# Attention scores on 128 rows: even and odd heads' keys in two zero-filled operands, with loads and weight remainders moved

### What does this kernel compute?

```python
q = (x @ Wq + bq).reshape(1, 1024, 16, 16); kv = (ctx @ Wkv + bkv).reshape(1, 1024, 2, 16, 16)
q, k, v = fq_sym(q / 4, -1), fq_sym(k, -1), fq_sym(v, 2)     # round to -127..127 times a scale
attn = softmax(einsum('bhqd,bhkd->bhqk', q, k))              # 16 heads, 1024 x 1024 each
attn = fq_unsigned(attn, -1)                                 # round to 0..255 times the row's maximum
x = x + einsum('bhqk,bhkd->bhqd', attn, v) @ Wp + bp
```

### What was edited?

The transposed keys exist twice. `kT[0]` keeps the rows of the even heads and has zeros in rows 64 to 127; `kT[1]` the other way round. Every score matmul contracts all 128 rows. GpSimd makes the two: it clears half of `kT[1]`, copies the odd heads' rows into the other half, then clears them in `kT[0]`. The query weights' load is issued before the key transposes. The fourth layer's loads wait until the third layer's normalised input is transposed, since their raw buffers now lie over `xn`. GpSimd's bias addition and weight remainders wait for the rounded queries. `e1`, `e1raw` and `e2raw` get other addresses.

```diff
-        kT = place("B", "kT", [P, HEADS // 2, T], BF16)
+        kT = [place("B", "kT0", [P, HEADS // 2, T], BF16), place("O", "kT1", [P, HEADS // 2, T], BF16)]
...
             sp.wait_ge(S["kv_plain"], 8)
+            load(wqraw[:, :, :], wq.rearrange("(k p) n -> p k n", p=P), "wq_in")
+            load(bqb[:, :], row(bq, D), "wq_in")
             sp.wait_ge(S["k_ready"], 3)
             for t in range(NT):
-                sp.dma_start_transpose(kT[:, :, t * P:(t + 1) * P],
+                sp.dma_start_transpose(kT[0][:, :, t * P:(t + 1) * P],
                                        wide[:, t, :, :].rearrange("p h w -> p (h w)")).then_inc(S["k_turned"], 16)
 
             sp.wait_ge(S["residual"], 2)
-            load(wqraw[:, :, :], wq.rearrange("(k p) n -> p k n", p=P), "wq_in")
-            load(bqb[:, :], row(bq, D), "wq_in")
+            sp.wait_ge(S["drained"], drained(FIRST[("norm", 2, 3)]))
             load(wpraw[:, :, :], wp.rearrange("(k p) n -> p k n", p=P), "moe_in")
...
-            pool.wait_ge(S["residual"], 2)
             pool.wait_ge(S["k_ready"], 3)
+            pool.wait_ge(S["v_round"], 2)
+            pool.memset(kT[1][0:SLOT, :, :], 0.0).then_inc(S["k_split"], 1)
+            pool.wait_ge(S["k_turned"], 16 * NT)
+            pool.wait_ge(S["k_split"], 1)
+            pool.tensor_copy(kT[1][SLOT:P, :, :], kT[0][SLOT:P, :, :]).then_inc(S["k_split"], 1)
+            pool.wait_ge(S["k_split"], 2)
+            pool.memset(kT[0][SLOT:P, :, :], 0.0).then_inc(S["k_split"], 1)
+            pool.wait_ge(S["k_split"], 3)
             pool.wait_ge(S["wq_high"], 1)
             pool.tensor_tensor(wql[:, :, :], wqraw[:, :, :], plain(wqh[:, :, :]), ALU.subtract).then_inc(S["wq_low"], 1)
 
-
+            pool.wait_ge(S["q_ready"], 2)
             pool.wait_ge(S["norm_ready"], 12)
...
-            pe.wait_ge(S["k_turned"], 16 * NT)
+            pe.wait_ge(S["k_split"], 3)
             for g in range(STEPS):
                 h, t = g // NT, g % NT
-                rows = slice(SLOT * (h % 2), SLOT * (h % 2) + 3 * HD)
...
-                    mm = pe.matmul(slot(g)[:, b * HALF:(b + 1) * HALF], qT[rows, h // 2, t * P:(t + 1) * P],
-                                   kT[rows, h // 2, b * HALF:(b + 1) * HALF], start=True, stop=True)
+                    mm = pe.matmul(slot(g)[:, b * HALF:(b + 1) * HALF], qT[:, h // 2, t * P:(t + 1) * P],
+                                   kT[h % 2][:, h // 2, b * HALF:(b + 1) * HALF], start=True, stop=True)
```

More of the change, by code:

```diff
@@ L174, in build @@
         X = place("", "X", [P, NT, D], FP32)
+        at["R"] = at[""]
         xn = place("", "xn", [P, NT, D], FP32)
@@ L222, in build @@
         dst = [place("A", f"dst{n}", [P, HALF], FP32R) for n in range(2)]
+        at["O"] = at["K"]
         kraw = place("K", "kraw", [P, NT, D], FP32)
@@ L230, in build @@
         at["B"] = base
-        kT = place("B", "kT", [P, HEADS // 2, T], BF16)
+        kT = [place("B", "kT0", [P, HEADS // 2, T], BF16), place("O", "kT1", [P, HEADS // 2, T], BF16)]
+        wqraw = place("B", "wqraw", [P, NK, D], FP32)
+        wqh = place("B", "wqh", [P, NK, D], FP32R)
+        wql = place("B", "wql", [P, NK, D], FP32R)
+        bqb = place("B", "bqb", [P, D], FP32)
         at["P"] = at["B"]
@@ L249, in build @@
         at["C"] = base + 54 * 1024
[L250 to L253, removed]
+        wpraw = place("R", "wpraw", [P, NK, D], FP32)
+        swraw = place("R", "swraw", [P, NK, 2, HID], FP32)
+        s2raw = place("R", "s2raw", [P, D], FP32)
+        wgraw = place("R", "wgraw", [P, NK, NE], FP32)
+        wdraw = place("R", "wdraw", [P, NK, 2 * LAT], FP32)
+        wuraw = place("R", "wuraw", [P, D], FP32)
+        assert at["R"] <= at["H"]
+        e1 = place("C", "e1", [P, NE, 2, HID], FP32R)
+        e1raw = place("C", "e1raw", [P, NE, 2, HID], FP32)
+        assert at["C"] <= at["O"] - NT * D * 8
+        at["C"] = at["O"]
         wph = place("C", "wph", [P, NK, D], FP32R)
         wpl = place("C", "wpl", [P, NK, D], FP32R)
-        bqb = place("C", "bqb", [P, D], FP32)
         bpb = place("C", "bpb", [P, D], FP32)
-        swraw = place("C", "swraw", [P, NK, 2, HID], FP32)
         swh = place("C", "swh", [P, NK, 2, HID], FP32R)
         swl = place("C", "swl", [P, NK, 2, HID], FP32R)
-        s2raw = place("C", "s2raw", [P, D], FP32)
         s2h = place("C", "s2h", [P, D], FP32R)
         s2l = place("C", "s2l", [P, D], FP32R)
-        wgraw = place("C", "wgraw", [P, NK, NE], FP32)
         wgs = place("C", "wgs", [P, NK, 2, NE], FP32R)
         wgh, wgl = wgs[:, :, 0, :], wgs[:, :, 1, :]
-        wdraw = place("C", "wdraw", [P, NK, 2 * LAT], FP32)
         wdh = place("C", "wdh", [P, NK, 2 * LAT], FP32R)
         wdl = place("C", "wdl", [P, NK, 2 * LAT], FP32R)
-        wuraw = place("C", "wuraw", [P, D], FP32)
         wuh = place("C", "wuh", [P, D], FP32R)
@@ L273, in build @@
         biasb = place("C", "biasb", [P, NE], FP32)
-        e1 = place("C", "e1", [P, NE, 2, HID], FP32R)
         e2 = place("C", "e2", [P, NE, 2, LAT], FP32R)
-        e1raw = place("C", "e1raw", [P, NE, 2, HID], FP32)
-        e2raw = place("C", "e2raw", [P, NE, LAT], FP32)
+        e2raw = place("G", "e2raw", [P, NE, LAT], FP32)
         at["D"] = base
@@ L315, in build @@
             "kv_plain", "k_biased", "k_scales", "k_steps", "k_ready", "v_round", "wkv_high", "wkv_low",
-            "wq_high", "wq_low", "bp_added", "q_ready", "k_turned", "q_turned0", "q_turned1",
+            "wq_high", "wq_low", "bp_added", "q_ready", "k_turned", "k_split", "q_turned0", "q_turned1",
             "scored", "reduced", "maxed", "exped", "landed0", "landed1", "landed2", "unpacked", "mix_done", "head_out",
```

### What did one profiled run look like?

How to read it: one execution, slowest core, us unless ns; L and a number is a source line. 1 busy time by engine, 2 the same in 40 slices (tenths; PEclk the granted TensorE clock), 3 DMA queues, 4 the chain that set the end, 5 groups by cost and what they waited for, 6 DMA issues and landing times.

```text
span 510.5 us, 7374 instructions
## 1 busy us (share of the span) xinstructions
PE 416.1 (82%) x2556; PEld 257.0 (50%) x2556; DVE 400.5 (78%) x555; ACT 318.5 (62%) x523; POOL 241.1 (47%) x270
## 2 busy tenths in 40 slices
PE   1677889597999947069999999999999669899985
PEld 1566778586878837012222323322222458566664
DVE  5799998638683377979988989999898376599994
ACT  3545552551222236069988989999888734799971
POOL 1756652402530004814555555655555730299980
PEclk9989999977999998555555555555555577999998
DMA  8711000000008019778788867778886600244432
GB/s 291 310 35 49 1 1 1 0 0 2 0 1 157 9 44 214 138 147 138 137 142 150 135 134 151 145 138 141 150 135 134 104 0 2 88 165 150 143 121 82
DMA packets 130693, 52.15 MB, mean 102 GB/s; under 512 B 119120, under 2 KB 127184, under 8 KB 130016
## 3 DMA queue, kind: packets, MB, share of 16 engines
q1 hardware_dynamic: 130656, 51.68, 46.0%
HBM read 21.19 MB, written 1.11 MB: 44 GB/s over the span
## 4 chain that ended last, share of the span: by engine, by line
PE 27%; DVE 26%; DMA 15%; POOL 13%; ACT 11%; issue 7%; SPq 0%; ACTq 0%; DVEq 0%; POOLq 0%
DVE smax L1035 8%; DMA pT<-pu 7%; ACT pu L722 6%; PE psum L1144 6%; DMA wb<-router_rows 6%; PE psum L1145 6%; PE psum L1299 5%; PE psum L1146 5%; POOL hp L588 5%; POOL pT L382 5%; DVE pl L805 3%; PE psum L1164 3%; DVE prod L845 3%; POOL smax L371 3%; ACT ph L596 2%
## 5 line engine op out<-in xcount | busy, mean ns | idle before, releaser
L722 ACT ACTIVATE pu<-psum,smax,qs 128x1024 uint16<-128x1024 f32 (+1 forms) x128 | 153.7, 1203 | 33.4 <-DVE smax L371 16.2
L1035 DVE TENSOR_REDUCE smax<-psum 128x1 f32<-128x1024 f32 x128 | 156.7, 1224 | 19.8 <-PE psum L1299 15.5
L1299 PE MATMUL psum<-kT,qT 48*128 48x512 bf16 x256 | 131.6, 617 | 30.6 <-DMA qT<-wide 17.0
L1284 PEld LDWEIGHTS psum<-vint,pT 128*128 128x128 f16 x1024 | 37.2, 106 | 103.6 <-issue 98.7
L382 POOL CAST pT<-word 128x1024 uint16<-128x1024 uint8 x64 | 66.3, 1037 | 17.4 <-DMA word<-pu 13.7
L588 POOL TENSOR_TENSOR hp<-hp,wb 128x512 f32<-128x512 f32 x32 | 50.8, 1611 | 33.9 <-DMA wb<-router_rows 33.5
L371 POOL TENSOR_SCALAR smax<-smax,nqs 128x1 f32<-128x1 f32 x120 | 32.1, 267 | 73.3 <-DVE smax L1035 69.5
L1284 PE MATMUL psum<-vint,pT 128*128 128x16 bf16 x1024 | 48.4, 177 | 4.4 <-POOL pT L382 3.6
L805 DVE TENSOR_TENSOR pl<-prod,ph 128x512 fp32r<-128x512 f32 x32 | 38.9, 1216 | 15.1 <-ACT ph L596 15.1
L596 ACT ACTIVATE ph<-prod 128x512 fp32r<-128x512 f32 x32 | 20.2, 632 | 40.6 <-DVE prod L845 39.8
L845 DVE TENSOR_TENSOR prod<-gate_s,psum 128x512 f32<-128x512 f32 x34 | 23.1, 679 | 27.8 <-PE psum L1146 15.7
(11 more groups left out here) (201 smaller groups left out, 911.8 us busy)
## 6 DMA issues: line engine op xcount, KB each, us to landing
wb<-router_rows SPq DMA_DIRECT2D x16, 512.0 KB, 3.6
cps<-in_cpw SPq DMA_DIRECT2D x3, 1024.0 KB, 12.4
X<-in_x SPq DMA_DIRECT2D x2, 512.0 KB, 4.0
craw<-in_ctx_t SPq DMA_DIRECT2D x1, 1024.0 KB, 7.8
tab<-in_table SPq DMA_DIRECT2D x1, 1024.0 KB, 10.4
side<-in_upper SPq DMA_DIRECT2D x1, 1024.0 KB, 14.4
e1raw<-in_rwg_t SPq DMA_DIRECT2D x2, 512.0 KB, 10.6
e1raw<-in_rw_t SPq DMA_DIRECT2D x2, 512.0 KB, 9.7
```

The costliest lines, as they stand in the source:

```text
L722: act.activation(counts(g), slot(g), ACT.Exp, bias=smax[g % 4][:, 1:2], scale=qs[:, t, h:h + 1], accum_out=zsum[h % 3][:, t:t + 1]).then_i ...
L1035: dve.reduce_max(smax[g % 4][:, 0:1], slot(g), AX.X).then_inc(S["reduced"], 1)
L1284: mm = pe.matmul(mixed[h % 2][:, t * HD:(t + 1) * HD], p[:, c * P:(c + 1) * P], vint[:, c, h * HD:(h + 1) * HD], start=c == 0, stop=c == N ...
L1299: mm = pe.matmul(slot(g)[:, b * HALF:(b + 1) * HALF], qT[rows, h // 2, t * P:(t + 1) * P], kT[rows, h // 2, b * HALF:(b + 1) * HALF], star ...
```

### How fast was the old version?

| | before |
|---|---|
| median of 3 runs | 511.88 us (510.87 to 513.03) |
| profiled execution, its time and its span | 512.31 us, 510.5 us |
| busy: TensorE, VectorE, ScalarE, GpSimd | 416.1, 400.5, 318.5, 241.1 us |
| granted TensorE clock, mean | 0.762 |
| score matmuls (L1299) | 256, mean 617 ns, 131.6 us |
| row maxima (L1035) | 128, mean 1224 ns, 156.7 us |
| exponentials (L722) | 128, mean 1203 ns, 153.7 us |
| GpSimd's unpacking (L382), 128x1024 | 64, mean 1037 ns, 66.3 us |
| GpSimd's idle time before the query remainder (L542) | 43.1 us |

### What was predicted before the run?

Attention was taken as bound by half-clock TensorE, then by VectorE at full clock. The sum was 511.9 - 7 + 4 + 1 = 510 us, likeliest 508.5, range 502 to 517.

### What happened to the run time?

The kernel now needs 2.0% more time.

The changed kernel is slower: 521.49 us median (519.38 to 524.17, 4 runs) against 511.38 us for the kernel before in the same comparison; ratio 1.0201, 95% interval 1.0142 to 1.026. The interval lies wholly above 1; whether the loss is more than 2% it leaves open. Its profiled execution took 521.92 us, with a span of 520.1 us at a mean granted clock of 0.779.

A forecast was written before the change was run, and what follows sets the result against it.

The forecast's parts named there:

- the undisturbed query scale: Before attention, the query's scale calculation no longer meets GpSimd: worth about 3 us, but not credited because of the later loads.
- the hold of the transposes: Before attention, expert loads starting 8 us later should hold the query transposes, so the scale's 3 us were not credited.
- the 1 us charged for late remainders: GpSimd's late weight remainders may block a few offsets: 1 us lost.
- a copy that might meet fewer subtractions: GpSimd's key copy may hold fewer VectorE subtractions than charged, one reason for 508.5 us instead of 510.
- The copy holds VectorE: In the layer before, GpSimd's estimated 8 us copy delays VectorE's two-input subtraction 6 us, TensorE's wait absorbing about 2: 4 us lost.
- The clock: In attention, full 128-row operands should lift TensorE's granted clock from 0.50 to full: 6 us saved over 128 steps.
- The way to the slower side: In attention, scores fill only about a third of each full-clock step, so the clock stays or falls to half: 517 us.
- The price of a step at full clock: In attention, VectorE then limits each step at an estimated 1.34 us, against 1.39 us before.
- The 1 us credited behind attention: About 1 us saved behind attention, besides the 6 us within it.

### Why was the prediction wrong?

The forecast was 508.5 us, in a range of 502 to 517; 521.49 was measured. The main cause of the slower kernel is the order of the loads. The fourth layer's loads now wait for the third layer's transposed input, so the 2 MB of expert weights sat in the DMA queue when the queries became ready. The first score matmul came 16.3 us after the queries instead of 7.5. The forecast had charged no more for this hold than the 3 us that it credited to the undisturbed query scale. With the expert loads alone issued ahead of the other loads the kernel took 510.38 us, 11.1 us less. The second cause is GpSimd's copy of the keys: with that copy alone made by a DMA it took 513.49 us. With both mended it took 505.03 us, under the 511 us of the kernel before.

The forecast's sum was 2 us less than before (about 510 us), shaved to 508.5; the profiled spans rose by 9.6 us. Of the 11.6 us between the two, the hold of the transposes, net of the scale's gain, makes 5.2, the clock that did not stay up 4.5, and the router 3.1; the other terms give 1.2 back, the 1 us charged for late remainders among them. The further 1.5 us were shaved off for a copy that might meet fewer subtractions and a part of the 3 us that might survive; neither happened.

- **The copy holds VectorE: right.** The forecast charged 4 us for a GpSimd copy that stands in the way of a two-input subtraction. The subtraction took 5.11 us instead of 0.69, and the next stage began 4.3 us later. The size is in part luck: the forecast put the subtraction 6 us late, with 2 us absorbed by a wait of TensorE; it was 4.4 us late and next to nothing was absorbed. The copy took 7.01 us (8 estimated), and the two memsets of 6.92 us held nothing, as forecast. The Trainium skill (SBUF — State Buffer, "Who interferes with whom") describes an exclusive lock between the two engines, taken by VectorE for two on-chip inputs only against a GpSimd operation that reads on-chip memory; the trace agrees, with 5.11 us beside the copy and 0.69 beside a memset.
- **The late loads hold the query transposes: right in kind, and the step that failed in size.** The forecast said only that this would eat the 3 us gained by the undisturbed query scaling. The scaling gained 3.6 us; the hold cost 8.8. The loads start 12.5 us later than before (189 to 201 us), not 8 as put down: the copy's 4.3 us push them too. Their last one was issued only at 215.06, which makes 2.8 of the 8.8 us. The other 6.0 come from the first transposes behind it: the very first took 5.83 us to issue and 9.7 us to land, the second 2.80 and 4.7 us, the later ones 1.3 and 3.3 us. That it waited for the 512 KB loads ahead of it, whose landing takes 9.7 to 10.8 us from issue, fits these times, and with those loads issued earlier every transpose took 1.28 to 1.34 us; the trace doesn't name the resource.
- **The clock: the rows do lift it, but the forecast let it stay up.** The likeliest case had full clock through all of attention and 6 us saved there. This is the second step that failed. The clock rose in stretches only, to a mean of 0.58 from 228 to 400 us, and the loop saved 1.6 us (177.91 to 176.36). The way to the slower side, that TensorE at full clock idles too much to hold it, was the truth for most of the loop; its price of 517 us failed because it kept the small sizes of the losses. Three kernels show this: with both losses mended, 48 rows gave a clock of 0.50 and a loop of 178.2 us, 128 rows 0.66 and 175.8 us; with one unread 384-column matmul added to each step the clock was 0.96, the loop 169.1 us and the kernel 496.93 us.
- **The price of a step at full clock: close.** The estimate was 1.34 us a step, limited by VectorE; measured were 169.05 us over 127 intervals, which is 1.33. That VectorE limits it is not shown: it was busy 110.4 of 120 us and ScalarE 110.5, and with two added matmuls a step the loop took 167.03 us, 1.32 a step. The full clock was worth 9.2 us against 48 rows and not 6, because the 48-row loop averaged 1.40 us a step, not 1.39, and the other 1.33, not 1.34.
- The 1 us credited behind attention was there: from the last row maximum to the router's result, without the router itself, it took 26.9 us instead of 27.9.
- **Not forecast: the router at half clock.** Its 32-column matmuls started 0.21 us apart in the profiled execution, 0.11 before, and cost 3.1 us. In the profiles of the edited kernels it took 3.1 to 3.2 us. This rests on single profiles: whether the changed kernel always meets it is open, though the medians fell by 2.4 and 2.8 us more than the earlier starts explain once either loss was mended. Why the clock stayed down is open too: TensorE's 16 transposes right ahead ran at 0.50 in both kernels, after TensorE had idled 4.9 and 5.0 us; before, the clock rose with the router's third matmul, and after the change it did not rise in the router's 6.8 us.
- The 1 us charged for GpSimd's late remainders was not there: they ended at 226.42, before the first step at 228.59. That was not only because the steps came late: with the expert loads first, the steps began at 220.33 and the remainders ended at 226.47, and GpSimd then still waited 1.85 us for its first data.

Of TensorE's clock, the Trainium skill (TensorE: Matmul & The Clock Gate, "What's actually happening") says that the gate follows how busy the engine has been. If busy is read as the profile's busy time, the old loop should by that rule have been at full clock, with 38.02 of 40 us busy; it was at 0.50. The measurement decides: here the rows of the matmuls counted as well.

What stays open is whether less added work would do: one matmul a step was enough for 0.96, and less was not tried.

### What carries over to other kernels?

A load that is only moved still moves everything behind it in the queue: before loads are delayed, look at what is issued next on that queue and when its data are ready, and count how long the queue then needs to drain. A GpSimd operation that reads on-chip memory is not free when it runs beside a critical VectorE operation of two on-chip inputs; a DMA copy or a memset was. If a stage's matmuls use few rows and the granted clock sits at 0.50 although TensorE looks busy, compare the clock and not the busy share, and try full rows and even unread work there: the price is TensorE time that the higher clock more than paid back.

### What did the runs show of the hardware?

- TensorE's clock depended on rows: 0.50 through 120 us with 48-row score matmuls, 0.66 with 128 rows of which 80 meet zero keys, in two kernels that are otherwise the same. In three further kernels with 128 rows it was 0.58, 0.64 and 0.66.
- Unread matmuls made the kernel faster: 505.03 us without, 496.93 with one of 384 columns a step, 496.24 with two (loops of 175.8, 169.1 and 167.0 us); the clock went from 0.66 to 0.96 and 1.00.
- GpSimd cleared or copied 8192 bfloat16 elements on 64 partitions in 6.92 and 7.01 us; VectorE's subtraction took 5.11 us beside the copy and 0.69 beside the memset.
- The eight transposes behind queued loads took 16.91 us to issue, and 10.90 with the loads out of the way; the first of them took 5.83 us to issue and 9.7 to land, the second 2.80 and 4.7, the others 1.3 and 3.3.
